# A vision tower on one core: the value sums without zeros and the final product in row halves; the local norm's mean as a 65th column of the output weights, the low token halves on GpSimd

## The chip, the cores and the metric

The kernel runs on 1 core of one Trainium2 chip. The metric is device time in microseconds (us) of one execution. Before the change three runs gave 1078.76 us (median; 1076.36 to 1080.31).

The core has five engines that work side by side, each through its own list in order: TensorE (PE in the rows; its weight loads are PEld), VectorE (DVE), ScalarE (ACT), GpSimd (POOL) and SyncE (SP), which only issues transfers. They wait for each other through semaphores.

## The reference, cut to what matters

Four images of 56 x 56 tokens with 64 channels go through three stages.

```python
# 1. shifted-window attention: 8 heads of 8 channels, windows of 4 x 4 tokens
h = softmax(Q K^T / sqrt(8) + pos_emb[rel] + shift masks) V      # per window and head
h = h @ w2.T + b2
# 2. global attention inside each image, 3136 tokens, one head of 64 channels
n = layernorm(h);  q, k, v = n @ Wq.T, n @ Wk.T, n @ Wv.T
h = h + (softmax(q @ k.T) * 64 ** -0.5) @ v
# 3. experts: one router decision per image, 2 of 8 experts, gelu, layer norm
n = layernorm(h)
h = h + layernorm(sum over the chosen e of w_e * expert_e(n) + n) * gamma + beta
```

`layernorm(h)` is (h - mean) / sqrt(var + 1e-5) over the 64 channels of a token.

## The kernel before

An image is 25 tiles of 128 tokens; five tiles (640 tokens) are a unit, so there are 20 units. The program has three stages, each written as an explicit order for every engine.

**Window stage** (loops `for it in range(UNITS + STAGES)` on every engine). It is a software pipeline of 28 iterations; in iteration `it` an engine does the step of stage s for unit `it - s`. Per iteration:

- TensorE, in this order: transposes the attention output of unit it-4 (L893), queries (L823), transposes the probabilities (L870), keys (L817), transposes finished tokens of unit it-6 (L912 to L915), the output projection (L900), repeats values (L847), weighted values (L884), scores (L859), values (L833).
- ScalarE: the exponential (L684), copies tokens (L689), biases the keys (L677, which overwrites what the head masks of the iteration before read), places the values in four copies (L698, which waits until the weighted values of the unit before last are read), and further copies.
- VectorE: reciprocal of the softmax sums (L1258), the sum of the norm over 64 channels (L1299), the scaled output (L1266), scores plus bias (L1234), the mean (L1306), the low half of the normed tokens (L1273), centring (L1313), the score maximum (L1245), then eight head masks of the keys (L1277, in four pairs) with the norm's square (L1319), sum (L1323) and variance (L1327) between the pairs, and the residual (L1251).
- GpSimd: subtracts the score maximum (L554), the norm's inverse root (L579), scales the tokens (L564), rounds them to f16, the high half (L572), and orders two or three bands of the next image (L548).

The normed tokens are kept as two f16 halves in `xnu`, high (rounded) and low (the rest). The last eight iterations drain the pipeline while the matrices of the global stage are made (`product_max` and its like).

**Global stage.** One list, `global_order`, gives the order of jobs for all engines, and `bank_order` assigns each job one of seven PSUM banks (0 to 3, 5 to 7) by a small table of costs. Jobs: Q makes queries, M a pair of score blocks whose maximum VectorE takes (L1356), T puts the maximum into the queries, E the energies (L1010, whose exponentials ScalarE takes, L748), V adds exp times tokens (L1021) into bank 4, F is the final product of a unit, L a remainder of M. Unit i's sums stand in bank 4 as two row halves: partitions 0 to 63 hold the sums of its first 320 queries, partitions 64 to 127 those of the other 320. `unnorm` (L737) copies both halves into `un`, whose other halves are zero: a [128, 640] array in which half of each column is zero. `finish` (L1000) multiplies five blocks of 128 columns of `un` by `wvx`, [128, 66], and VectorE's `close` (L1381 to L1387) divides by the sum, scales by 64^-0.5 and adds to `h`. F of unit i-1 stands behind the first V of unit i, and the second V behind F; then come three M pairs.

**Expert stage.** Routing, two experts per image, output. The diff doesn't touch it, but the last unit's F, its norm and sums over the last image stand ahead of the router.

## Time and profile before

| | |
|---|---|
| three runs, median | 1078.76 us |
| the profiled execution | 1081.19 us |
| its span, first to last instruction | 1079.4 us |
| PE busy / PEld busy | 994.2 us (92%) / 569.9 us (53%) |
| DVE busy | 755.1 us (70%) |
| ACT busy | 670.2 us (62%) |
| POOL busy | 198.7 us (18%) |
| chain that ended last | PE 71%, DVE 10%, ACT 8%, issue 5% |
| window stage | to about 220.3 us |
| global stage | to about 962 us |

The profile is one execution by the hardware profiler; the 1.8 us between its time and its span lie ahead of the first and behind the last instruction. Busy time of TensorE overstates its work, since matmuls overlap; the chain of waits says what was late. The granted clock of TensorE is in the row PEclk of the page, in tenths of full speed (2.4 GHz).

### The profile page before, as it was taken

What the parts mean: (1) busy time and instruction counts of PE and PEld (TensorE: products, weight loads), DVE (VectorE), ACT (ScalarE), POOL (GpSimd) and SP (SyncE); (2) the same over time, 40 slices, a digit from 0 to 9 for tenths busy, and PEclk for the clock granted to TensorE, in tenths of its full rate; (3) what the DMA queues carried; (4) which work ended last, traced back from release to release, by engine and by line L of the source; (5) the groups of instructions that cost most, each with busy time, mean ns of one, the idle gap of its engine ahead of it and who ended that gap; (6) DMA issues with size and microseconds to landing.
All of it is one profiled execution on the core that took longest, in us unless ns stands there. A gap on an engine that the chain in (4) does not pass through costs nothing.

```text
span 1079.4 us, 24867 instructions
## 1 busy us (share of the span) xinstructions
PE 994.2 (92%) x9835; PEld 569.9 (53%) x9835; DVE 755.1 (70%) x1604; ACT 670.2 (62%) x1468; POOL 198.7 (18%) x266
## 2 busy tenths in 40 slices
PE   4589999659999999999999999999999999999992
PEld 3477777514555555555555555555555555565551
DVE  6489999885767766776677677767776676313774
ACT  3578888405665666566656665666566656744771
POOL 2245544400000000000000000000000000100785
PEclk9899999858999999999999999999999999988996
DMA  9630000000000000000000000000000000001233
GB/s 146 84 44 3 3 3 4 2 1 1 2 1 2 1 1 2 1 1 1 1 1 2 2 1 2 1 2 1 1 2 1 2 1 2 1 2 40 66 84 94
DMA packets 48410, 16.38 MB, mean 15 GB/s; under 512 B 43880, under 2 KB 48040, under 8 KB 48296
## 3 DMA queue, kind: packets, MB, share of 16 engines
q1 hardware_dynamic: 47872, 14.22, 8.2%
q8 instruction: 79, 1.29, 0.5%
q10 hardware_dynamic: 424, 0.58, 0.2%
q14 instruction: 35, 0.29, 0.1%
HBM read 11.51 MB, written 6.49 MB: 17 GB/s over the span
## 4 chain that ended last, share of the span: by engine, by line
PE 71%; DVE 10%; ACT 8%; issue 5%; SPq 2%; POOL 2%; DMA 1%; ACTq 0%; DVEq 0%; POOLq 0%
PE banks L1021 26%; PE bank L1010 19%; PE bank L970 5%; ACT scr L748 5%; PE banks L1010 3%; DVE scr L1277 3%; PE bank L1098 2%; DVE scr L1356 2%; PE bank L1000 2%; ACT scr L698 2%; PE bank L1087 1%; PE bank L884 1%; ACT scr L728 1%; PE banks L847 1%; PE banks L1087 1%
## 5 line engine op out<-in xcount | busy, mean ns | idle before, releaser
L748 ACT ACTIVATE scr<-bank,sc 128x320 f32<-128x320 f32 x861 | 387.6, 551 | 153.3 <-PE bank L1010 152.8
L1356 DVE TENSOR_REDUCE scr<-bank 128x1 f32<-128x512 f32 x513 | 321.7, 683 | 109.2 <-PE bank L970 93.0
L1021 PE MATMUL banks<-scr,xv 128*64 128x320 f32 x2000 | 316.4, 443 | 0.0
L1010 PE MATMUL bank<-scr,xt 128*128 128x320 f16 x1722 | 272.3, 301 | 1.7 <-DVE scr L1367 1.4
L1010 PEld LDWEIGHTS bank<-scr,xt 128*128 128x128 f16 x1722 | 160.2, 98 | 100.6 <-DVE scr L1356 18.4
L1021 PEld LDWEIGHTS banks<-scr,xv 128*64 128x64 f32 x2000 | 124.6, 136 | 124.0 <-ACT scr L748 32.8
L579 POOL TENSOR_TENSOR ln_s<-ln_s,nhalf 128x5 f32<-128x5 f32 x50 | 59.8, 1196 | 706.6 <-DVE ln_s L1149 624.6
L970 PE MATMUL bank<-xt,scr 64*128 64x512 f16 x513 | 95.4, 391 | 8.3 <-DVE scr L1356 5.3
L748 ACT ACTIVATE scr<-banks,sc 128x320 f32<-128x320 f32 x139 | 76.6, 551 | 20.1 <-PE banks L1010 20.1
L1277 DVE TENSOR_SCALAR scr<-scr,cs 128x320 f32<-128x320 f32 x160 | 72.1, 497 | 1.6 <-ACT scr L677 1.6
L1356 DVE TENSOR_REDUCE scr<-banks 128x1 f32<-128x512 f32 x87 | 59.4, 683 | 16.6 <-PE bank L970 16.5
L970 PEld LDWEIGHTS bank<-xt,scr 64*128 64x128 f16 x513 | 25.4, 94 | 74.2 <-ACT scr L748 55.5
L1010 PE MATMUL banks<-scr,xt 128*128 128x320 f16 x278 | 61.2, 302 | 0.0
L698 ACT ACTIVATE scr<-banks 32x640 f32<-32x640 f32 x80 | 55.4, 693 | 8.6 <-PE bank L884 7.1
L1381 DVE RECIPROCAL scr<-bank 128x5 f32<-128x5 f32 x17 | 3.3, 195 | 73.7 <-PE bank L1000 73.7
L728 ACT ACTIVATE scr<-bank 128x320 f16<-128x320 f32 x34 | 13.8, 437 | 56.6 <-PE bank L959 56.6
L737 ACT ACTIVATE scr<-banks 64x320 f32<-64x320 f32 x40 | 17.3, 432 | 40.9 <-PE banks L1021 40.4
L970 PE MATMUL banks<-xt,scr 64*128 64x512 f16 x87 | 34.2, 393 | 1.7 <-DVE scr L1356 1.2
L777 ACT ACTIVATE scr<-bank,scr 128x320 f32<-128x320 f32 x40 | 21.3, 532 | 21.5 <-PE banks L1087 21.5
L1010 PEld LDWEIGHTS banks<-scr,xt 128*128 128x128 f16 x278 | 26.2, 98 | 15.5 <-issue 2.9
L554 POOL TENSOR_TENSOR scr<-scr 128x640 f32<-128x640 f32 x20 | 25.8, 1288 | 46.2 <-DVE scr L1245 46.1
L859 PE MATMUL bank<-scr 128*32 128x128 f32 x800 | 27.9, 275 | 6.4 <-issue 6.1
(217 smaller groups left out, 1236.1 us busy)
## 6 DMA issues: line engine op xcount, KB each, us to landing
scr<-in_x SPq DMA_DIRECT2D x6, 756.0 KB, 8.8
tokens<-scr SPq DMA_DIRECT2D x20, 160.0 KB, 2.0
out<-tokens SPq DMA_DIRECT2D x52, 56.0 KB
scr<-in_experts SPq DMA_DIRECT2D x8, 129.0 KB, 2.1
scr<-in_x SPq DMA_DIRECT2D x2, 476.0 KB, 7.9
scr<-in_x SPq DMA_DIRECT2D x2, 280.0 KB, 6.1
cs<-in_cst ACTq DMA_DIRECT2D x1, 342.0 KB, 4.4
wt<-in_wts SPq DMA_DIRECT2D x1, 297.5 KB, 4.1
```

What stands on the lines that cost most here:

```text
L554: g.tensor_tensor(s, s, bc(mx.rearrange("p (n o) -> p n o", o=1), [128, UT * NH, WT]), ALU.subtract).then_inc(S["scores_shifted"], 1)
L579: g.tensor_tensor(y, var, nhalf[:, :], ALU.pow).then_inc(S["root_ready"], 1)
L698: a.activation(vb[u % 2][r, :, 16 * q:16 * q + 16].rearrange("p (i n) c -> p i n c", i=2), two[r, :].rearrange("p (i n) -> p i n", i=2)[:, ...
L728: a.activation(qh[i % 3][:, HF * hf:HF * hf + HF], out_bank("Q", i, hf)[:, 0:HF], ACT.Copy).then_inc(S["query_high"], 1)
L748: a.activation(p32[g % NP][:, HF * hf:HF * hf + HF], out_bank("E", i, k, hf)[:, 0:HF], ACT.Exp, scale=sc[:, 1:2]).then_inc(S["exp_ready"], 1)
L859: l = t.matmul(bank[5 + tt // 4][32 * q:32 * q + 32, tt % 4 * 128:tt % 4 * 128 + 128], qb[u % 2][:, p, :], km[:, p, :, :], start=True, sto ...
L970: t.matmul(pair[side][:, 0:KC], qh[i % 3][r, tt * 128:tt * 128 + 128], xt[r, c0:c0 + KC], start=True, stop=True).then_inc(S["job_computed" ...
L1000: l = t.matmul(bk_[:, 66 * j:66 * j + 66], un[:, 128 * j:128 * j + 128], wvx[:, :], start=True, stop=True)
L1010: l = t.matmul(bk_[:, 0:HF], xt[:, kt * 128:kt * 128 + 128], q[i % 3][:, HF * hf:HF * hf + HF], start=j == 0, stop=j == 1)
L1021: l = t.matmul(bank[4][64 * hf:64 * hf + 64, 0:HF], xv[:, kt, :], p32[s % NP][:, HF * hf:HF * hf + HF], start=k == 0, stop=k == TILES - 1)
L1277: v.tensor_scalar(km[:, :, hh, :], halves(kk), cs[:, C_HEAD + hh:C_HEAD + hh + 1], None, ALU.mult).then_inc(S["key_head_masked"], 1)
L1356: v.tensor_reduce(mxk[i % 2][:, n // NKC, k:k + 1], out_bank("M", i, n, side)[:, 0:KC], AX.X, ALU.max).then_inc(S["job_used"], 1)
```

## The change

Three edits.

1. **Value sums without zeros.** `un` becomes [128, 320], the two row halves of bank 4 side by side as they are; one copy fills it, and it is no longer cleared. `finish` multiplies the halves by themselves: six matmuls with 64 rows, in three pairs of a lower (rows 0 to 63) and an upper one (rows 64 to 127), into two banks, `lower` (tiles 0 to 2) and `upper` (tiles 3 and 4). `close` handles the upper bank, then the lower one. The factor 64^-0.5 moves into `wvx`. F now takes two banks, so the costs of F in `bank_order` change, and by them the bank of nearly every job; the order of the jobs doesn't.
2. **The mean as a column.** Each half of the window stage's output weights gets a 65th column, the mean of its 64 columns, made once at the start. The projection (130 instead of 128 columns) then gives each token's mean, and VectorE adds the bias's mean (`b2m`) to it. The norm's sum and scaling go.
3. **Low halves on GpSimd.** `low_tokens` leaves VectorE and follows the high half on GpSimd.

```diff
-        un = cut(UTOK)
+        un = cut(HF)
...
-        WRITES = {"E": 2, "M": 2, "L": 1, "Q": 1, "T": 1, "F": 1, "V": 0}
+        WRITES = {"E": 2, "M": 2, "L": 1, "Q": 1, "T": 1, "F": 2, "V": 0}
...
-                            k = 5
+                            k = (5, 7)[part]
...
                 g.wait_ge(S["tokens_high"], u + 1)
+                g.tensor_tensor(xnu[:, :, C:C + 63], xvu, xnu[:, :, 0:63], ALU.subtract).then_inc(S["tokens_normed"], 1)
+                g.wait_ge(S["tokens_normed"], u + 1)
...
-                for hf in range(2):
-                    r = slice(64 * hf, 64 * hf + 64)
-                    a.activation(un[r, HF * hf:HF * hf + HF], bank[4][r, 0:HF], ACT.Copy).then_inc(S["sums_copied"], 1)
+                a.activation(un, bank[4][:, 0:HF], ACT.Copy).then_inc(S["sums_copied"], 1)
...
             def finish(i):
-                t.wait_ge(S["sums_copied"], 2 * i + 2)
-                bk_ = freed("F", i, 0)
-                for j in range(UT):
-                    l = t.matmul(bk_[:, 66 * j:66 * j + 66], un[:, 128 * j:128 * j + 128], wvx[:, :], start=True, stop=True)
-                l.then_inc(S["job_computed"], 1)
+                t.wait_ge(S["sums_copied"], i + 1)
+                upper, lower = (freed("F", i, 0, part) for part in range(2))
+                lo, hi = slice(0, 64), slice(64, 128)
+                t.matmul(lower[:, 0:66], un[lo, 0:128], wvx[lo, :], start=True, stop=True)
+                t.matmul(upper[:, 0:66], un[hi, 64:192], wvx[hi, :], start=True, stop=True)
+                t.matmul(lower[:, 66:132], un[lo, 128:256], wvx[lo, :], start=True, stop=True)
+                t.matmul(upper[:, 66:132], un[hi, 192:HF], wvx[hi, :], start=True, stop=True).then_inc(S["job_computed"], 1)
+                t.matmul(lower[lo, 132:198], un[lo, 256:HF], wvx[lo, :], start=True, stop=True)
+                t.matmul(lower[hi, 132:198], un[hi, 0:64], wvx[hi, :], start=True, stop=True).then_inc(S["job_computed"], 1)
...
             def product_max():
-                v.wait_ge(S["band_ordered"], 3 * NW)
-                ch(v.memset(un, 0.0))
...
             def residual(u):
-                v.tensor_tensor(hu, bank[7][:, 0:UT * C].rearrange("p (t c) -> p t c", c=C),
+                pr = bank[7][:, 0:UT * WO].rearrange("p (t c) -> p t c", c=WO)
+                v.tensor_scalar(m_.rearrange("p (t o) -> p t o", o=1), pr[:, :, C:WO], b2m, None, ALU.add).then_inc(S["means_ready"], 1)
+                v.tensor_tensor(hu, pr[:, :, 0:C],
...
-                    summed = ch.mark(v.tensor_reduce(s_, hu, AX.X, ALU.add))
...
-                    meant = ch.mark(v.tensor_scalar(m_, s_, 1.0 / C, None, ALU.mult))
-                if ux is not None:
-                    low_tokens(ux)
...
             def close(i):
-                ch(v.reciprocal(rd.rearrange("p (t o) -> p t o", o=1), pr[:, :, 64:65]))
-                ch(v.tensor_scalar(rd, rd, float(C) ** -0.5, None, ALU.mult))
-                l = v.tensor_tensor(a3_, pr[:, :, 0:C], bc(rd.rearrange("p (t o) -> p t o", o=1), [128, UT, C]), ALU.mult)
-                l.then_inc(S["job_used"], 1)
+                rd3 = rd.rearrange("p (t o) -> p t o", o=1)
+                for part, tt, n in ((0, 3, 2), (1, 0, 3)):
+                    v.wait_ge(S["job_computed"], job_of["F", i, 0, part] + 1)
+                    pr = out_bank("F", i, 0, part)[:, 0:66 * n].rearrange("p (t c) -> p t c", c=66)
+                    ch(v.reciprocal(rd3[:, tt:tt + n, :], pr[:, :, 64:65]))
+                    v.tensor_tensor(a3_[:, tt:tt + n, :], pr[:, :, 0:C], bc(rd3[:, tt:tt + n, :], [128, n, C]), ALU.mult).then_inc(S["job_used"], 1)
```

TensorE at a unit's border in the global stage, between its first and second V, before:

```order
L1021 MATMUL banks<-scr,xv 64x320 x2
L1000 MATMUL bank<-wvx,scr 128x66 x5
L1021 MATMUL banks<-scr,xv 64x320 x2
L970 MATMUL bank<-xt,scr 128x512 x3
L970 MATMUL banks<-xt,scr 128x512
```

and of the change (V is L1032 there, M is L977):

```order
L1032 MATMUL banks<-scr,xv 64x320 x2
L1007 MATMUL bank<-wvx,scr 128x66
L1008 MATMUL bank<-wvx,scr 128x66
L1009 MATMUL bank<-wvx,scr 128x66
L1010 MATMUL bank<-wvx,scr 128x66
L1011 MATMUL bank<-wvx,scr 64x66
L1012 MATMUL bank<-wvx,scr 64x66
L1032 MATMUL banks<-scr,xv 64x320 x2
L977 MATMUL bank<-xt,scr 128x512 x3
L977 MATMUL banks<-xt,scr 128x512
```

The place of F stays; five matmuls over all rows became six over half of them.

VectorE in an iteration of the window stage, from one residual to the first head masks, before:

```order
L1251 TENSOR_TENSOR h<-bank,wt 128x320
L1258 RECIPROCAL scr<-bank 128x40
L1299 TENSOR_REDUCE ln_s<-h 128x5
L1266 TENSOR_TENSOR scr<-bank,scr 128x320
L1234 TENSOR_TENSOR scr<-bank,bias 128x512
L1234 TENSOR_TENSOR scr<-bank,bias 128x128
L1306 TENSOR_SCALAR ln_s<-ln_s 128x5
L1273 TENSOR_TENSOR scr<-xv,scr 128x5x63
L1313 TENSOR_TENSOR ln_c<-h,ln_s 128x320
L1245 TENSOR_REDUCE scr<-scr 128x40
L1277 TENSOR_SCALAR scr<-scr,cs 128x20x16 x2
```

and of the change (L1266 is the mean, L1267 the residual, L1317 the centring, L1259 the maximum, L1287 the masks):

```order
L1266 TENSOR_SCALAR ln_s<-bank,wt 128x5
L1267 TENSOR_TENSOR h<-bank,wt 128x320
L1274 RECIPROCAL scr<-bank 128x40
L1282 TENSOR_TENSOR scr<-bank,scr 128x320
L1248 TENSOR_TENSOR scr<-bank,bias 128x512
L1248 TENSOR_TENSOR scr<-bank,bias 128x128
L1317 TENSOR_TENSOR ln_c<-h,ln_s 128x320
L1259 TENSOR_REDUCE scr<-scr 128x40
L1287 TENSOR_SCALAR scr<-scr,cs 128x20x16 x2
```

Sum, scaling and low half are gone; centring follows the biased scores directly, and the mean stands ahead of the residual.

GpSimd in the same iteration of the change, from the inverse root to the subtraction of the next maximum (L579 is the new low half):

```order
L586 TENSOR_TENSOR ln_s<-ln_s,nhalf 128x5
L569 TENSOR_TENSOR xv<-ln_c,ln_s 128x5x63
L577 CAST scr<-xv 128x5x63
L579 TENSOR_TENSOR scr<-xv,scr 128x5x63
L553 COPY xw<-scr 128x112 x3
L559 TENSOR_TENSOR scr<-scr 128x640
```

The low half stands between the high half and the band copies; the rest is as before.

## Rows read from the trace of the kernel before

**Rows 1.** Stretches: from:to, length, busy (count) of PE PEld DVE ACT POOL, clock, DMA

```profile
72.50:192.50 120.00, 112.81 (x2771) 92.46 (x2775) 115.99 (x295) 105.51 (x183) 62.48 (x91) 1.00 0.01 3
250.00:959.00 709.00, 705.60 (x5095) 369.61 (x5091) 483.18 (x940) 453.75 (x1065) 38.77 (x38) 1.00 0.00 1
```

**Rows 2.** The chain that ended last, 250 to 940 us, shares by line

```profile
by line: PE banks L1021 38.9%; PE bank L1010 27.7%; ACT scr L748 8.4%; PE bank L970 8.3%; PE banks L1010 4.4%; issue 3.0%; PE bank L1000 2.9%; ACT scr L728 1.7%; PE banks L970 1.5%; PE bank L959 1.1%; PE bank L991 0.6%; PE banks L1000 0.5%;
```

**Rows 3.** Timeline at a unit's border: start, length, engine, line, count, idle before

```profile
499.61 0.89 ACT L737 ACTIVATE scr<-banks 64x320 f32<-64x320 f32 x2 [2.11 <-PE banks L1021]
...
503.02 1.33 PE L1000 MATMUL banks<-wvx,scr 128*128 128x66 f32 x10
504.28 0.76 PE L1021 MATMUL banks<-scr,xv 128*64 128x320 f32 x4
504.38 0.20 DVE L1381 RECIPROCAL scr<-banks 128x5 f32<-128x5 f32 x1 [3.31 <-PE banks L1000]
...
504.82 0.49 DVE L1383 TENSOR_TENSOR scr<-banks,scr 128x320 f32<-128x320 f32 x1
```

**Rows 4.** Timeline in the expert stage: matmul pairs on row halves (64*128, 64*64)

```profile
1012.52 0.33 PE L1111 MATMUL bank<-cs,scr 64*64 64x64 f32 x4
...
1012.78 0.18 PEld L1087 LDWEIGHTS bank<-scr 64*128 64x128 f32 x1
...
1012.79 0.18 PEld L1087 LDWEIGHTS banks<-scr 64*128 64x128 f32 x1
...
1012.89 0.19 PEld L1087 LDWEIGHTS bank<-scr 64*128 64x128 f32 x1
```

**Rows 5.** Groups by line, whole program: a ScalarE copy of 128x320 from PSUM

```profile
L728 ACT ACTIVATE scr<-bank 128x320 f16<-128x320 f32 x34 | 13.8, 437 | 56.6 <-PE bank L959 56.6
```

**Rows 6.** Groups of VectorE, 72.5 to 192.5 us: busy us, mean ns, idle before

```profile
L1273 DVE TENSOR_TENSOR scr<-xv,scr 128x315 f16<-128x315 f32 x14 | 6.7, 480 | 0.0
...
L1299 DVE TENSOR_REDUCE ln_s<-h 128x5 f32<-128x320 f32 x14 | 5.9, 425 | 0.0
...
L1306 DVE TENSOR_SCALAR ln_s<-ln_s 128x5 f32<-128x5 f32 x14 | 2.6, 187 | 0.0
```

**Rows 7.** Timeline, ScalarE and TensorE over one iteration of the window stage

```profile
156.64 1.51 PE L884 MATMUL bank<-scr 128*32 128x72 f32 x80
...
158.10 0.53 ACT L677 ACTIVATE scr<-bank,wt 128x320 f32<-128x320 f32 x1 [0.46 <-DVE scr L1277]
...
158.53 2.84 ACT L698 ACTIVATE scr<-banks 32x640 f32<-32x640 f32 x4
...
164.83 1.51 PE L884 MATMUL bank<-scr 128*32 128x72 f32 x80
...
166.73 0.68 ACT L698 ACTIVATE scr<-banks 32x640 f32<-32x640 f32 x1
```

**Rows 8.** Timeline, GpSimd and VectorE in an iteration with band copies

```profile
134.27 0.45 POOL L572 CAST scr<-xv 128x315 f16<-128x315 f32 x1
...
135.40 0.56 DVE L1313 TENSOR_TENSOR ln_c<-h,ln_s 128x320 f32<-128x320 f32 x1
...
136.62 1.69 DVE L1277 TENSOR_SCALAR scr<-scr,cs 128x320 f32<-128x320 f32 x2
136.84 1.28 POOL L554 TENSOR_TENSOR scr<-scr 128x640 f32<-128x640 f32 x1 [0.73 <-DVE scr L1245]
```

**Rows 9.** Timeline as the window stage drains: a tiny VectorE operation beside GpSimd

```profile
204.52 0.72 POOL L564 TENSOR_TENSOR xv<-ln_c,ln_s 128x315 f32<-128x315 f32 x1
204.72 0.54 DVE L1180 TENSOR_TENSOR wvx<-cs 128x2 f32<-128x2 f32 x1
```

**Rows 10.** The chain that ended last, 203 to 221 us: start, length, what

```profile
205.98 0.60 DVE scr L1184
...
212.99 0.49 DVE ln_c L1313
...
217.83 0.50 DVE scr L1273
```

**Rows 11.** The same chain behind the last V

```profile
959.94 1.33 PE bank L1000 x10
```

More of the change, by code:

```diff
@@ L77, in constants @@
     return c
-W_Q, W_K, W_V, W_O, W_BV, W_B2, W_POS, W_BQ, W_BK = 0, 128, 256, 384, 512, 513, 577, 593, 594
-W_END = 595
+W_Q, W_K, W_V, W_O, W_BV, W_B2, W_POS, W_BQ, W_BK = 0, 128, 256, 384, 514, 515, 580, 596, 597
+W_END = 598
+WO = C + 1
 X_W1, X_W2, X_B2, X_B1, X_B2T = 0, NF, NF + C, NF + 2 * C, NF + 2 * C + 1
@@ L113, in vit_tower @@
         nhalf = sb("nhalf", [128, UT])
-        wqb, wkb, wvb, w2b = (wt[:, c:c + 128] for c in (W_Q, W_K, W_V, W_O))
+        wqb, wkb, wvb = (wt[:, c:c + 128] for c in (W_Q, W_K, W_V))
+        w2b = wt[:, W_O:W_O + 2 * WO]
         bqc, bkc = wt[:, W_BQ:W_BQ + 1], wt[:, W_BK:W_BK + 1]
         bvc, b2r = wt[0:C, W_BV:W_BV + 1], wt[:, W_B2:W_B2 + C]
+        b2m = wt[:, W_B2 + C:W_B2 + C + 1]
         bqs = sb("bqs", [128, 1])
@@ L234, in vit_tower @@
             "residual_ready",
+            "output_mean_ready",
+            "means_ready",
             "variance_ready",
@@ L383, in bank_order @@
                     if i >= 1:
-                        act = max(act, step_end[i - 1, TILES - 1] + 100) + 910
+                        act = max(act, step_end[i - 1, TILES - 1] + 100) + 455
                         sums[i - 1] = act + HANDOVER_NS
@@ L396, in bank_order @@
                         if (kind, i) == ("F", UNITS - 1):
-                            k = 5
+                            k = (5, 7)[part]
                         ready = max(wait, free[k])
-                    if kind == "M" and part == 1:
+                    if kind in ("M", "F") and part == 1:
                         pe = max(pe, ready)
@@ L426, in bank_order @@
                     else:
-                        dve, end = start + 1490, start + 930
+                        dve, end = start + (500, 1110)[part], start + (500, 580)[part]
                     free[k] = end + HANDOVER_NS
@@ L898, in project @@
                 t.wait_ge(S["win_out_t_copied"], u + 1)
+                if u == 0:
+                    t.wait_ge(S["output_mean_ready"], 1)
                 for j in range(3):
-                    l = t.matmul(bank[7][:, 128 * j:128 * j + 128], ots[:, 128 * j:128 * j + 128], w2b, start=True, stop=True)
+                    l = t.matmul(bank[7][:, 2 * WO * j:2 * WO * j + 2 * WO], ots[:, 128 * j:128 * j + 128], w2b, start=True, stop=True)
                 l.then_inc(S["projection_ready"], 1)
@@ L1017, in values @@
                 if k == 0 and i >= 1:
-                    t.wait_ge(S["sums_copied"], 2 * i)
+                    t.wait_ge(S["sums_copied"], i)
                 t.wait_ge(S["exp_ready"], 2 * s + 2)
@@ L1178, in product_max @@
                 v.wait_ge(S["glob_products_ready"], 2)
-                ch(v.tensor_copy(wvx[:, 0:64], bank[5][:, 128:192]))
+                ch(v.tensor_scalar(wvx[:, 0:64], bank[5][:, 128:192], float(C) ** -0.5, None, ALU.mult))
                 ch(v.tensor_tensor(wvx[:, 64:66], cs[:, C_ID + 63:C_ID + 65], cs[:, C_ID + 127:C_ID + 129], ALU.add))
@@ L1218, in _ @@
             v.wait_ge(S["win_weights_loaded"], NW1)
+            w2m = w2b.rearrange("p (n c) -> p n c", c=WO)
+            ch(v.tensor_reduce(w2m[:, :, C:WO], w2m[:, :, 0:C], AX.X, ALU.add))
+            v.tensor_scalar(w2m[:, :, C:WO], w2m[:, :, C:WO], 1.0 / C, None, ALU.mult).then_inc(S["output_mean_ready"], 1)
             v.wait_ge(S["value_bias_projected"], 1)
-            v.tensor_tensor(b2r, bank[7][:, 0:C], b2r, ALU.add).then_inc(S["residual_ready"], 1)
+            ch(v.tensor_tensor(b2r, bank[7][:, 0:C], b2r, ALU.add))
+            ch(v.tensor_reduce(b2m, b2r, AX.X, ALU.add))
+            v.tensor_scalar(b2m, b2m, 1.0 / C, None, ALU.mult).then_inc(S["residual_ready"], 1)
             def biased_scores(u):
@@ L1267, in normed_out @@
                                 bc(rden.rearrange("p (t h o) -> p t h o", h=NH, o=1), [128, UT, NH, 8]), ALU.mult).then_inc(S["win_out_picked"], 1)
-            def low_tokens(u):
-                v.wait_ge(S["tokens_high"], u + 1)
-                xvu = xv[:, unit_tiles(u), 0:63]
-                v.tensor_tensor(xnu[:, :, C:C + 63], xvu, xnu[:, :, 0:63], ALU.subtract).then_inc(S["tokens_normed"], 1)
             def head_key(u, hh):
@@ L1281, in _ @@
             for it in range(UNITS + STAGES):
-                uo, us, ul, ux, uk = (unit_of(it, z) for z in (4, 2, 5, 6, 1))
+                uo, us, ul, uk = (unit_of(it, z) for z in (4, 2, 5, 1))
                 def masks(h0):
@@ L1304, in _ @@
                 if ul is not None:
-                    ch.done(summed)
-                    meant = ch.mark(v.tensor_scalar(m_, s_, 1.0 / C, None, ALU.mult))
-                if ux is not None:
-                    low_tokens(ux)
-                if ul is not None:
-                    ch.done(meant)
+                    v.wait_ge(S["residual_ready"], ul + 2)
+                    v.wait_ge(S["means_ready"], ul + 1)
                     if ul >= 1:
@@ L1532 @@
         r = slice(64 * hf, 64 * hf + 64)
-        for c, m in ((W_Q, w1[:, 0]), (W_K, w1[:, 1]), (W_O, a["L0_tok_w2"])):
+        for c, m in ((W_Q, w1[:, 0]), (W_K, w1[:, 1])):
             wts[r, c + 64 * hf:c + 64 * hf + 64] = m.T
+        wts[r, W_O + WO * hf:W_O + WO * hf + C] = a["L0_tok_w2"].T
         wts[r, W_BQ], wts[r, W_BK] = b1[:, 0], b1[:, 1]
```

9 lines of the change are left out of this document (3 added, 6 removed).

## The prediction

> **What bounds the kernel now.** I read the stretches first. The window stage in its steady part, 72.5 to 192.5 us, has VectorE busy 116.0 of 120 us, TensorE 112.8 and ScalarE 105.5 at full clock; the global stage, 250 to 959 us, has TensorE busy 705.6 of 709 us, VectorE 483 and ScalarE 454 [rows 1]. So the same saving on VectorE can be worth much in the first and little in the second. The chain of waits then says which engine was late: in the global stage some 84% of it are TensorE's matmuls, ScalarE has 10%, VectorE does not appear, and the final product L1000 stands in it with 2.9% and 0.5% [rows 2], that is 3.4% of 690 us or 23 us. The timeline at a unit's border shows F as 1.26 us of TensorE, from 503.02 to the next V at 504.28, with VectorE idle for 3.31 us ahead of it and ScalarE 2.11 us ahead of its copy [rows 3].
>
> In the window stage no single engine is the bound, which the reader sees when he follows one iteration around [rows 7]. The value copies L698 start at 158.53; the weighted values L884, which close TensorE's part of that iteration, end at 164.83 + 1.51 = 166.34; the next copies need just these and start at 166.73. Nothing of VectorE is inside these 7.81 us. VectorE enters only through the 0.39 us behind them: the key copy L677 stands ahead of L698 on ScalarE and waits for the last head mask (idle "<-DVE scr L1277"). If it did not, a handover of some 0.1 us would be left, so about 0.3 us of that 8.2 us iteration belong to VectorE. Over the 14 iterations of the stretch that is an upper bound near 4 us, whatever VectorE is relieved of.
>
> **Part 1, F on TensorE.** Before, ten steps of load and matmul (two for each fp32 product) take 1.26 us, 0.126 us each, for only 66 columns moved: the loads of 128 columns are the price [rows 3]. The nearest rows for half the rows are in the expert stage: two products on the two row halves put their first loads at 1012.78 and 1012.79 and the second at 1012.89, so a step of the pair took 0.11 us for both [rows 4]. Pairs one and two of the new F are then 4 steps of 0.126 us, 0.50 us. The third pair has 64 x 64 tiles; four steps of such a pair, from 1012.52 to 1012.79, took 0.27 us with two tiles side by side [rows 4]. Sum 0.77 us, saving 0.49. The upper bound is a third pair that costs two steps of half width, 0.13, saving 0.63; the lower one is that row halves load in turn, 8 x 0.126 + 0.27 = 1.28 us, saving nothing. I take 0.55, since the 0.126 also carries F's two borders with V, which come once. F lies on the chain in each unit: 20 x 0.55 = 11.0 us.
>
> The rule that speaks against this is in the Trainium skill, "TensorE: Matmul & The Clock Gate", section "LDWEIGHTS (loading the stationary operand)": the time goes by the columns of the weights, and fewer rows make a load no shorter. By it alone, with loads in turn, F would be 1.28 us. The same page, "The mechanism", lets loads overlap where their row groups differ. The pair at 1012.78 fits the second sentence, but its matmuls move 320 columns and could hide a load that came second.
>
> **Part 1, ScalarE and VectorE.** The two copies of 64 partitions take 0.89 us [rows 3]; one of 128 x 320 should take what L728 does, 0.44 [rows 5]. From 499.6 on TensorE works on energies and the first V until F at 503.02, and the copy is done at 500.5, so the 0.45 us are covered 19 times. At the very end nothing covers them: F follows the last copy [rows 11], one saving of 0.45. The closing on VectorE, 0.20 + 0.17 + 0.49 [rows 3], becomes two reciprocals of 0.20 and two products that share the 192 and 128 columns (together between 0.49 and 0.98; 0.65 taken): about 0.2 us longer, but it starts some 0.5 us earlier and VectorE was idle. No cost.
>
> What is new is the second bank. F and the three M pairs behind it want eight banks of seven, so the last M waits until `upper` or `lower` is read. F would start at 503.0; `upper` is ready near 503.8 and read near 504.4, `lower` near 505.0; with V at 503.7 the third M comes near 504.8. I see at most 0.1 us, and put it at nothing; without that cover it is rival C.
>
> **Part 2 and 3, the steady window stage.** VectorE loses 0.43 + 0.19 + 0.48 us per iteration [rows 6] and gains a small operation on 5 columns of the kind of L1306, 0.19 at most: net 0.9 us. Only the part behind the biased scores (L1306 and L1273, which together hold the centring up by about 0.53 us, their starts being closer than their lengths) can bring the masks forward; the sum L1299 lay beside the scores on TensorE. And the low half now runs on GpSimd at the wrong moment. The cast ends at 134.72 [rows 8]; the low half, of the size of L564's 0.72 [rows 9], would run from 134.8 to 135.5. The centring, now free to start at 135.40 - 0.53 = 134.9, reads two tiles from SBUF. What that means shows where the stage drains: an operation on 2 columns beside L564 took 0.54 us and ended at 205.26, just behind L564 at 205.24 [rows 9]. So the centring would wait until 135.5 and end near 135.9; before, it ended at 135.96 [rows 8]. The 0.53 us are gone.
>
> The Trainium skill, "SBUF — State Buffer", section "Who interferes with whom", says the same as a rule: a tensor_tensor with both inputs in SBUF and GpSimd's reads exclude each other for the whole instruction. The trace agrees with 0.54 us for 2 columns.
>
> Where the scores came late on TensorE, the low half is over by then, and up to 0.5 us are won. Against this the band copies come 0.8 us later on GpSimd, and with them the subtraction L554, which holds the first pair of masks (1.69 us, of which L554's 1.28 is the cause [rows 8]). Bounds: 4 us won (all of VectorE's share), or 0.3 us lost in each of the 14 iterations, 4 us. I take 1 us won, nearer to nothing, since the one row that decides shows the gain taken away. The 65th column is two columns more on 120 matmuls of 128: nothing.
>
> **The drain, 192.5 to 220.3 us.** Here one unit's norm is a single chain. The clearing of `un` goes, 0.60 us on the chain [rows 10]. The last centring at 212.99 stood behind the low half of the unit before, which waited for GpSimd; now it needs only the scaled tokens, one cast (0.45 us) and a half operation earlier, about 0.9. The last low half moves from VectorE (0.50 at 217.83) to GpSimd at some 0.72: 0.2 lost. Sum 1.3 won; between 0.5, if the exclusion delays more steps, and 2.4.
>
> **Sum.** 11.0 + 0.45 + 1 + 1.3 = 13.7 us off the profiled execution's 1081.2 (span 1079.4 and 1.8 around it). That execution is 2.4 us above the median of the three runs, 1078.8; what a median will show is 1078.8 - 13.7 = 1065.
>
> **The rivals.**
> A. Row halves load in turn. For it: F is bound by loads, and no row shows a load-bound pair of full width. Against: the pair at 1012.78. The 11 us go, 2.7 stay: 1076.
> B. The window stage falls back on its ring. For it: VectorE has 0.9 us less. Against: the exclusion [rows 9]. 4 instead of 1, and 2.4 instead of 1.3 in the drain: 1061. More is not to be had, since the 7.81 us hold no VectorE.
> C. The eighth bank. If `lower` is read only after the whole closing, the third M waits some 0.6 us, the energies behind it for VectorE's maxima some 0.4, and TensorE works in order: 1.0 us in each unit, 20 in all against 13.7 won: 1085. It decides from 0.7 us per unit. Against: VectorE idle 3.31 us ahead of F [rows 3].
> D. The later L554 costs the full 0.3 us per iteration: 5 us more than my sum, 1070.
>
> **Chances.** The forecast 0.58, A 0.15, B 0.12, C 0.06, D 0.09. From no change a measurement can tell about 0.5%, 5.4 us here. Faster by more than that holds for the forecast, B, D and a part of A: 0.82; within it most of A: 0.12; slower C: 0.06. The range from 1059 to 1075 takes in B and D and the forecast with F's saving between 0.3 and 0.63 us, and leaves out C and most of A.
>
> **What would show it.** F at a unit's border from its first matmul to the next V: 0.65 to 0.8 us if I am right, 1.28 by A. M and energies behind F without idle time before them; if TensorE there waits for VectorE's closing, C. In the window stage a centring of about 1 us recorded length that ends with GpSimd's low half, and L698 still 0.2 us or more behind L884; a plain 0.48 us centring would be B. The window stage should end near 218, the global stage be 11 us shorter. A window stage shorter by over 6 us, or a unit that is not shorter by 0.4 to 0.65 us, would prove the sum wrong.

## The result and the profile after

The changed kernel took 1065.37 us (median of 4 runs, 1061.97 to 1066.27) beside 1078.68 us for the one before on the same chip; the ratio is 0.9871, 95% interval 0.9847 to 0.9895. The forecast was 1065, range 1059 to 1075. The profiled execution took 1065.69 us with a span of 1063.9, so 15.5 us less than the profiled one of before, 2.2 more than the medians differ by.

First the same two kinds of stretch as in [rows 1], steady window stage and global stage (from:to, length, busy time and count of PE, PEld, DVE, ACT, POOL, granted clock, DMA share, GB/s):

```profile
72.50:192.50 120.00, 113.37 (x2890) 93.99 (x2883) 111.66 (x272) 107.06 (x185) 74.23 (x106) 1.00 0.01 4
247.00:947.00 700.00, 696.72 (x5127) 362.93 (x5125) 483.83 (x959) 445.48 (x1045) 38.80 (x38) 1.00 0.01 1
```

VectorE lost 4.3 us of the 120, GpSimd took 11.7. The global stage is bounded as before: TensorE busy 99.5% at full clock. What became shorter there is F, which shows in the chain of the same 690 us as [rows 2]: its old line held 3.4%, its new ones (L1007, L1011, L1009 among the twelve largest) 2.3%.

```profile
by line: PE banks L1032 39.6%; PE bank L1021 28.3%; PE bank L977 8.4%; ACT scr L753 8.4%; PE banks L1021 4.7%; issue 3.0%; ACT scr L735 1.7%; PE banks L977 1.5%; PE bank L966 1.0%; PE bank L1007 1.0%; PE bank L1011 0.7%; PE bank L1009 0.6%;
```

The timeline at a unit's border, against [rows 3] (start, length, engine, line, count):

```profile
497.17 0.32 PE L1007 MATMUL bank<-wvx,scr 64*128 64x66 f32 x1
497.17 0.32 PE L1008 MATMUL bank<-wvx,scr 64*128 64x66 f32 x1
497.33 0.27 PE L1007 MATMUL bank<-wvx,scr 64*128 64x66 f32 x1
...
497.44 0.27 PE L1009 MATMUL bank<-wvx,scr 64*128 64x66 f32 x1
...
497.55 0.27 PE L1009 MATMUL bank<-wvx,scr 64*128 64x66 f32 x1
...
497.76 0.27 PE L1011 MATMUL bank<-wvx,scr 64*64 64x66 f32 x1
...
497.87 0.22 PE L1011 MATMUL bank<-wvx,scr 64*64 64x66 f32 x1
...
498.02 0.76 PE L1032 MATMUL banks<-scr,xv 128*64 128x320 f32 x4
```

Lower and upper half start within 10 ns of each other. From first step to the next V F takes 0.85 us (0.857 in the mean over the borders) where it took 1.26. The steps follow at 0.16, 0.11 and 0.11, then 0.21 to the tiles of 64 x 64, 0.11 and 0.15. The unit, from F to F in the mean of 18, went from 35.87 to 35.46 us: 0.41 less, F's whole saving and nothing else.

In the window stage the low half and the centring, against [rows 8]:

```profile
133.75 0.45 POOL L577 CAST scr<-xv 128x315 f16<-128x315 f32 x1
134.28 0.79 POOL L579 TENSOR_TENSOR scr<-xv,scr 128x315 f16<-128x315 f32 x1
134.34 1.07 DVE L1317 TENSOR_TENSOR ln_c<-h,ln_s 128x320 f32<-128x320 f32 x1
```

The centring comes second, stands until GpSimd is done at 135.07 and needs another 0.34 us. Over the stretch its mean is 688 ns, where the same instruction had 532. The ring, against [rows 7]:

```profile
156.52 1.51 PE L889 MATMUL bank<-scr 128*32 128x72 f32 x80
...
157.82 0.53 ACT L684 ACTIVATE scr<-bank,wt 128x320 f32<-128x320 f32 x1 [0.31 <-DVE scr L1287]
158.25 2.84 ACT L705 ACTIVATE scr<-banks 32x640 f32<-32x640 f32 x4
```

L705 starts 0.22 us behind the weighted values, before 0.38. Taken over twelve iterations at full clock (value copies from iteration 8 to 20) that wait was 0.42 us in the mean and is 0.19; the way from there to the end of the weighted values is 8.2 us in both. The stretch took 102.86 us and takes 100.77. The first queries of the global stage start at 217.11 (220.26 before).

At the end, the last copy of the value sums, F, and GpSimd's last addition:

```profile
947.80 0.44 ACT L742 ACTIVATE scr<-banks 128x320 f32<-128x320 f32 x1 [0.94 <-PE banks L1032]
...
948.29 0.32 PE L1007 MATMUL bank<-wvx,scr 64*128 64x66 f32 x1 [0.54 <-ACT scr L742]
...
955.13 0.86 POOL L619 TENSOR_TENSOR h<-h,ber 128x320 f32<-128x320 f32 x1 [0.80 <-DVE xw L1166]
```

From the copy to that addition 7.33 us; in the trace of before, in the next fence, 8.40:

```profile
959.00 0.89 ACT L737 ACTIVATE scr<-banks 64x320 f32<-64x320 f32 x2 [0.94 <-PE banks L1021]
...
967.40 0.86 POOL L612 TENSOR_TENSOR h<-h,ber 128x320 f32<-128x320 f32 x1 [0.81 <-DVE xw L1155]
```

### The profile page after: what moved, and what is told of

It reads as the page before. It is cut to its first block, busy times and chain, and to the rows that moved or that the text cites. A ratio compares the mean times of both kernels' runs of the same rounds, so it can differ in the third digit from the quotient of the medians.

```text
span 1063.9 us, 24930 instructions
## 1 busy us (share of the span) xinstructions
PE 981.6 (92%) x9875; PEld 560.6 (53%) x9875; DVE 747.3 (70%) x1587; ACT 661.7 (62%) x1448; POOL 214.7 (20%) x286
## 4 chain that ended last, share of the span: by engine, by line
PE 75%; ACT 9%; DVE 5%; issue 5%; POOL 2%; SPq 2%; DMA 1%; ACTq 0%; POOLq 0%; DVEq 0%
PE banks L1032 26%; PE bank L1021 19%; PE bank L977 6%; ACT scr L753 5%; PE banks L1021 3%; PE bank L1109 2%; ACT scr L705 2%; PE bank L889 2%; DVE scr L1360 2%; PE banks L852 2%; PE bank L1098 1%; PE bank L1054 1%; DVE scr L1287 1%; ACT scr L735 1%; PE banks L1098 1%
## 5 line engine op out<-in xcount | busy, mean ns | idle before, releaser
L1032 PE MATMUL banks<-scr,xv 128*64 128x320 f32 x2000 | 316.3, 443 | 0.0
L1032 PEld LDWEIGHTS banks<-scr,xv 128*64 128x64 f32 x2000 | 124.6, 136 | 124.0 <-ACT scr L753 32.8
L977 PE MATMUL bank<-xt,scr 64*128 64x512 f16 x514 | 95.3, 391 | 8.8 <-DVE scr L1360 5.3
L753 ACT ACTIVATE scr<-banks,sc 128x320 f32<-128x320 f32 x146 | 80.2, 549 | 22.6 <-PE banks L1021 22.5
L1287 DVE TENSOR_SCALAR scr<-scr,cs 128x320 f32<-128x320 f32 x160 | 72.0, 496 | 1.3 <-ACT scr L684 1.3
L1021 PE MATMUL banks<-scr,xt 128*128 128x320 f16 x292 | 64.2, 302 | 0.0
L977 PEld LDWEIGHTS bank<-xt,scr 64*128 64x128 f16 x514 | 25.3, 94 | 73.6 <-ACT scr L753 55.3
L705 ACT ACTIVATE scr<-banks 32x640 f32<-32x640 f32 x80 | 55.5, 694 | 9.1 <-PE bank L889 7.6
L1387 DVE RECIPROCAL scr<-bank 128x3 f32<-128x3 f32 (+1 forms) x39 | 6.6, 170 | 67.3 <-PE bank L1010 67.3
L977 PE MATMUL banks<-xt,scr 64*128 64x512 f16 x86 | 33.8, 394 | 1.2 <-DVE scr L1360 1.2
L619 POOL TENSOR_TENSOR h<-h,ber 128x320 f32<-128x320 f32 x20 | 17.3, 864 | 85.1 <-DVE xw L1166 85.1
L889 PE MATMUL bank<-scr 128*32 128x72 f32 x1600 | 32.0, 231 | 2.4 <-issue 2.4
L742 ACT ACTIVATE scr<-banks 128x320 f32<-128x320 f32 x20 | 8.7, 437 | 40.4 <-PE banks L1032 40.4
```

What stands on the lines that cost most here:

```text
L705: a.activation(vb[u % 2][r, :, 16 * q:16 * q + 16].rearrange("p (i n) c -> p i n c", i=2), two[r, :].rearrange("p (i n) -> p i n", i=2)[:, ...
L753: a.activation(p32[g % NP][:, HF * hf:HF * hf + HF], out_bank("E", i, k, hf)[:, 0:HF], ACT.Exp, scale=sc[:, 1:2]).then_inc(S["exp_ready"], 1)
L889: l = t.matmul(bank[0][32 * q:32 * q + 32, tt * (C + NH):(tt + 1) * (C + NH)], pts[:, p, WT * w:WT * w + 2 * WT], vb[u % 2][:, w0 + w, :], ...
L977: t.matmul(pair[side][:, 0:KC], qh[i % 3][r, tt * 128:tt * 128 + 128], xt[r, c0:c0 + KC], start=True, stop=True).then_inc(S["job_computed" ...
L1021: l = t.matmul(bk_[:, 0:HF], xt[:, kt * 128:kt * 128 + 128], q[i % 3][:, HF * hf:HF * hf + HF], start=j == 0, stop=j == 1)
L1032: l = t.matmul(bank[4][64 * hf:64 * hf + 64, 0:HF], xv[:, kt, :], p32[s % NP][:, HF * hf:HF * hf + HF], start=k == 0, stop=k == TILES - 1)
```

## The experiments

Each was timed beside the kernel before on the same chip.

| kernel | median us | ratio to before, 95% |
|---|---|---|
| part 1 alone (f_only) | 1067.4 | 0.9884, 0.9858 to 0.9910 |
| part 2 alone (mean_only) | 1078.1 | 1.0002, 0.9987 to 1.0017 |
| part 3 alone (low_only) | 1078.9 | 1.0006, 0.9990 to 1.0021 |
| parts 1 and 2 (mean_low_dve) | 1065.8 | 0.9875, 0.9854 to 0.9896 |
| F in the order lo, lo, hi, hi (f_in_turn) | 1065.2 | 0.9885, 0.9857 to 0.9914 |
| middle tile whole (f_whole) | 1068.1 | 0.9901, 0.9873 to 0.9930 |
| middle tile first (third_first) | 1064.3 | 0.9870, 0.9842 to 0.9898 |
| low half behind the band copies (low_last) | 1065.2 | 0.9873, 0.9849 to 0.9898 |
| F on one row half (f_one_half) | 1072.4 | 0.9955, 0.9938 to 0.9972 |
| late closing (late_close) | 1061.8 | 0.9848, 0.9818 to 0.9878 |
| changed kernel again (after_again) | 1065.4 | 0.9878, 0.9860 to 0.9896 |
| late closing again (late_close_again) | 1064.2 | 0.9871, 0.9852 to 0.9890 |

### Which part moved the time

The kernel before with part 1 alone, with part 2 alone, with part 3 alone, and the changed kernel without part 3. The hunks are those of the change; without part 3 the old order on VectorE is back:

```diff
                     part = biased_scores(us)
+                if ux is not None:
+                    low_tokens(ux)
```

> Part 1 alone on the kernel before (value sums without zeros, F in row halves; window stage's norm as before). Theory: all that F gives is read at a unit's border, 1.26 - 0.85 = 0.41 us in each of 20 units, 8.2 us, with 0.45 for the copy at the end and 0.6 for the clearing that goes: 1078.7 - 9.3 = 1069.4 us (1068 to 1071). The rest of the end, some 3 us less in the one profile of the changed kernel, is then the place of the clock's dips in that execution and not this part. Rival: the end is shorter through the change itself, 1066.5 us, and its span from the last V is 116.5 us here too, not near 120. Second rival: the window stage gave more than its 3 us and F less; then 1072 or above.

> Part 2 alone on the kernel before: the mean as a 65th column, low half still on VectorE ahead of the centring, F as before. Theory: the centring still stands behind the low half, which waits for GpSimd's cast, so of the 0.43 + 0.19 - 0.21 = 0.41 us less on VectorE only what lies behind the weighted values counts: the value copies from iteration 8 to 20 take 102.9 us less 1 to 2, the whole 1077.5 us (1076 to 1079). Rival: the mean was the whole of what the window stage gained: steady stage 100.8 us (2.1 less), drain 2 us less, the whole 1075.5 or below.

> Part 3 alone on the kernel before: the low halves on GpSimd, mean as before, F as before. Theory of the exclusion: the centring now waits for GpSimd's low half where it waited behind VectorE's, a centring of 0.7 to 1.1 us recorded, and nothing is gained in the steady stage: value copies from iteration 8 to 20 102.9 us (within 0.7), drain 0.5 less, the whole 1078 us (1077 to 1079.5). Rival: 0.48 us less on VectorE is 0.48 us less on the ring in each of 12 iterations: 97 to 100 us, the whole 1073 to 1075. Second rival: the later band copies and subtraction cost 0.3 us in each iteration: 106 us, the whole 1082.

> The changed kernel without part 3: low halves back on VectorE, ahead of the centring. Theory of the exclusion: in the steady stage GpSimd's low half holds the centring up as long as VectorE's own did, so the value copies from iteration 8 to 20 take 100.8 us within 0.7; in the drain the last centring stands behind a low half again, 0.9 us, less 0.2 that the last low half is shorter: 1065.4 + 0.7 = 1066 us (1065 to 1067.5). Rival: the low half on GpSimd is what the steady stage gained: 102.9 us and 1068 us or above.

Part 1 is nearly all of it. Its F takes 0.857 us at the border and its unit 35.46 us, as in the changed kernel. It came out 2 us below what was expected, and its end, 115.4 us from the last V on (116.5 in the profile of the changed kernel, 120.9 before), was on the side of the rival. So a part of the shorter end is the change (below).

Parts 2 and 3 alone are no difference that can be told; their whole times, and that of parts 1 and 2, lie in the ranges of the theories. What parts 2 and 3 add to part 1 is also too small for these times: 0.9884 for part 1 against 0.9871 and 0.9878 for all three parts is 0.6 to 1.4 us, with intervals of 2 to 3 us to either side. It can be read from the traces alone. The wait of the value copies behind the weighted values is 0.37 us in the mean with part 1 alone, 0.43 with part 3 alone, 0.31 with part 2, 0.31 with parts 1 and 2, and 0.19 to 0.29 (mean 0.24) in the eight executions that have all parts in this place. From iteration 8 to 20 it is 103.9 and 102.9 us without parts 2 and 3, 102.8 with 2 alone, 103.1 with 3 alone, 102.2 with parts 1 and 2, and 101.3 in the mean of those eight. Two executions of one code lie up to 2 us apart here, so of single executions only the wait is read. For this stretch the theory for part 3 held (102.9); that for part 2 (1 to 2 us less than 102.9) did not, and parts 1 and 2 came between theory (100.8) and rival (102.9).

Part 3 alone showed where the exclusion goes when the centring is not the one that comes second. The timeline of that kernel:

```profile
126.39 0.79 POOL L574 TENSOR_TENSOR scr<-xv,scr 128x315 f16<-128x315 f32 x1
126.58 0.62 DVE L1308 TENSOR_SCALAR ln_s<-ln_s 128x5 f32<-128x5 f32 x1
127.23 0.49 DVE L1313 TENSOR_TENSOR ln_c<-h,ln_s 128x320 f32<-128x320 f32 x1
```

The mean's multiplication of 5 columns, 0.19 us in [rows 6], now took 0.62 (0.55 in the mean over the stretch) and ended with GpSimd's low half; the centring behind it was a plain 0.49, not the 0.7 to 1.1 expected. Either way VectorE stands until GpSimd is done.

### Is it the halves side by side

```diff
                 t.matmul(lower[:, 0:66], un[lo, 0:128], wvx[lo, :], start=True, stop=True)
+                t.matmul(lower[:, 66:132], un[lo, 128:256], wvx[lo, :], start=True, stop=True)
                 t.matmul(upper[:, 0:66], un[hi, 64:192], wvx[hi, :], start=True, stop=True)
-                t.matmul(lower[:, 66:132], un[lo, 128:256], wvx[lo, :], start=True, stop=True)
```

> The changed kernel with F's first four products in another order: both of the lower rows, then both of the upper (lo, lo, hi, hi where it was lo, hi, lo, hi); nothing else. Theory (a row half's load and product run beside the other half's, which is what F's 0.41 us are): three of the four meetings of a lower and an upper step are lost at 0.11 us each, F goes from 0.85 to 1.15-1.2 us at the border, 20 x 0.33 = 6.6 us: 1072 us (1070 to 1073.5). Rival (64 rows are a cheaper load by themselves, or the steps are short for another reason, and the order doesn't matter): 1065.4, within 1 us, F 0.85.

The time is the rival's, 1065.2 us, and F 0.863. But the rows show that the order of the program did not set the order of the work. L1007 and L1008 are the lower half's two products, L1009 and L1010 the upper half's:

```profile
496.85 0.32 PE L1007 MATMUL bank<-wvx,scr 64*128 64x66 f32 x1
496.87 0.32 PE L1009 MATMUL bank<-wvx,scr 64*128 64x66 f32 x1
...
497.12 0.27 PE L1008 MATMUL bank<-wvx,scr 64*128 64x66 f32 x1
497.14 0.27 PE L1010 MATMUL bank<-wvx,scr 64*128 64x66 f32 x1
```

L1009, third in the program, started 0.25 us ahead of L1008, second in it. Each half took its own next product. So this run could not tell the theories apart, and the next one put all six products on the lower rows:

```diff
-                t.matmul(upper[:, 0:66], un[hi, 64:192], wvx[hi, :], start=True, stop=True)
+                t.matmul(upper[:, 0:66], un[lo, 64:192], wvx[lo, :], start=True, stop=True)
...
-                t.matmul(lower[hi, 132:198], un[hi, 0:64], wvx[hi, :], start=True, stop=True).then_inc(S["job_computed"], 1)
+                t.matmul(lower[hi, 132:198], un[lo, 0:64], wvx[lo, :], start=True, stop=True).then_inc(S["job_computed"], 1)
```

> The changed kernel with all six products of F taken from the lower 64 rows (the upper half's sums are left out of the output, the counts and shapes of TensorE's work stay). Asks what the order lo, lo, hi, hi left open, since there the upper products started 13 ns behind the lower ones all the same. Theory (two row halves run side by side, each step 0.11 us; on one half they must follow one another): the four products of the pairs take 8 steps, 0.45 us more, and the two of 64 x 64 up to 0.1 more: F 1.3 to 1.4 us, 20 x 0.5 = 10 us, 1075.5 us (1073 to 1077). Rival (a load of 64 rows costs half of one of 128): F 0.85 to 0.95, 1065.4 to 1067.

```profile
498.83 0.43 PE L1007 MATMUL bank<-wvx,scr 64*128 64x66 f32 x2
499.11 0.38 PE L1008 MATMUL bank<-wvx,scr 64*128 64x66 f32 x2
499.33 0.38 PE L1009 MATMUL bank<-wvx,scr 64*128 64x66 f32 x2
499.55 0.38 PE L1010 MATMUL bank<-wvx,scr 64*128 64x66 f32 x2
499.87 0.27 PE L1011 MATMUL bank<-wvx,scr 64*64 64x66 f32 x1
499.87 0.27 PE L1012 MATMUL bank<-wvx,scr 64*64 64x66 f32 x1
...
500.13 0.76 PE L1032 MATMUL banks<-scr,xv 128*64 128x320 f32 x4
```

F is 1.30 us, each product of 64 rows takes two steps of 0.11 as one of 128 rows did, and the unit 35.90 us, where it is 35.46 with the halves side by side and 35.87 before: F's gain is gone. The 0.44 us are four steps, those of the two pairs; the two tiles of 64 x 64 lie on different columns and still start together at 499.87. F is in the theory's range, the whole 0.6 us below it, on a chip where the kernel before took 1077.0. By the ratios the loss is 0.8% or 9 us (20 x 0.44 = 8.8); by the medians, on another chip, 7. The gain is the overlap alone. The Trainium skill, "TensorE: Matmul & The Clock Gate", section "LDWEIGHTS (loading the stationary operand)", has it that fewer rows do not shorten a load; these steps of 0.11 us agree.

Whether it is the load that takes the 0.11 us is not shown. The steps of the 64 x 64 tiles, with half the columns of weights, took 0.11 as well (497.76 to 497.87 in the changed kernel). In the same trace 40 steps with 64 columns of weights and a single moving column, where F has 66, follow each other at 0.06:

```profile
949.52 2.47 PE L1064 MATMUL banks<-ones,xw 128*64 128x1 f32 x40
```

### Where F's 0.1 us more went

```diff
-                t.matmul(lower[lo, 132:198], un[lo, 256:HF], wvx[lo, :], start=True, stop=True)
-                t.matmul(lower[hi, 132:198], un[hi, 0:64], wvx[hi, :], start=True, stop=True).then_inc(S["job_computed"], 1)
+                t.matmul(lower[:, 132:198], un[:, 256:384], wvx[:, :], start=True, stop=True).then_inc(S["job_computed"], 1)
```

(with two copies into the old layout and zeros in 128 of its columns), and the same two products of 64 x 64 unchanged but ahead of the pairs:

> The changed kernel with the zeros back for the middle tile alone: value sums copied in two halves as before, the first two pairs in row halves, the middle tile as one product of 128 rows (128 x 66) instead of two of 64 x 64. Theory (0.2 us lie between the last step of the pairs and the first of the 64 x 64 tiles, where other steps are 0.11 apart: the change of the tile's columns costs 0.1): F 0.77 us, 1.6 us less in 20 units, against 0.45 for the second copy at the end and 0.2 for the small clearing: 1064.4 us (1063 to 1066). Rival (any change of the tiles' rows or columns costs the 0.1): F 0.85 to 0.9, 1066 to 1067.

> The changed kernel with F's middle tile (the two of 64 x 64) ahead of the two pairs, and in each pair the upper half first. Theory (the 0.2 us gap belongs to the change between tiles of 64 and 128 columns, and V's are tiles of 64 columns): the gap ahead of the middle tile goes, one between it and the pairs comes, and the pairs meet V: F between 0.75 and 0.9 us, 1063.5 to 1066.5, no difference that can be told. Rival (the eighth bank is what counts: the upper half is now done 0.2 us later and the closing starts later): TensorE waits behind F for a bank, 0.3 us or more in each unit, 1071 or above.

The middle tile whole, where L1013 is that product:

```profile
500.01 0.27 PE L1011 MATMUL banks<-wvx,scr 64*128 64x66 f32 x1
...
500.22 0.44 PE L1013 MATMUL banks<-wvx,scr 128*128 128x66 f32 x2
500.59 0.76 PE L1033 MATMUL banks<-scr,xv 128*64 128x320 f32 x4
```

0.21 us ahead of a tile of 128 rows, as ahead of one of 64 columns; F 0.96 us and 1068.1, the rival's side and a little beyond it. With the middle tile first the pairs come 0.16 us behind it (496.22 to 496.38) and V 0.21 behind the pairs, F again 0.857: the gap moves and stays. Wherever rows or columns of the tile change, 0.15 to 0.21 us stand where steps of one shape are 0.11 apart: some 0.05 to 0.1 us each time. The Trainium skill, "TensorEngine Tiling (Array Packing)", "Key Properties", says that a change of the tiling mode drains TensorE; the rows agree, at 0.05 to 0.1 us.

### Does the exclusion cost, and does the eighth bank

GpSimd's low half behind the band copies of the next iteration instead of ahead of them:

```diff
                         for wi in range(3 * s_, min(NW, 3 * s_ + 3)):
                             order(b, wi)
+                u = unit_of(it, 6)
+                if u is not None:
+                    low_half(u)
```

> The changed kernel with GpSimd's low half behind the band copies of the next iteration instead of ahead of them. Theory (the wait of the value copies behind the weighted values is 0.19 us in the mean now, 0.1 of it a handover, so TensorE and ScalarE's ring is the bound): the centring is a plain 0.48 us and the masks come up to 0.5 us earlier, but the value copies from iteration 8 to 20 gain 1 us at most; drain within 0.5; the whole 1064.5 us (1063.5 to 1066). Rival (the exclusion's 0.5 us still stand on the path): 12 to 14 x 0.4, 1060.

1065.2 us, as expected; the wait is 0.24 us. The centring is 0.54 us in this iteration, but the first masks take the exclusion in its place, 2.25 us for the two that took 1.69 in [rows 8]. Over the stretch the centring's mean is still 640 ns (688 in the changed kernel, 532 before), so the run did not take the exclusion away but moved it, and only in part:

```profile
135.29 0.54 DVE L1324 TENSOR_TENSOR ln_c<-h,ln_s 128x320 f32<-128x320 f32 x1
...
136.40 0.79 POOL L583 TENSOR_TENSOR scr<-xv,scr 128x315 f16<-128x315 f32 x1
...
136.48 2.25 DVE L1294 TENSOR_SCALAR scr<-scr,cs 128x320 f32<-128x320 f32 x2
```

The bank, with a copy ahead of the first reciprocal:

```diff
+                    if part == 0:
+                        ch(v.tensor_copy(a3_, h[:, unit_tiles(i), :]))
                     ch(v.reciprocal(rd3[:, tt:tt + n, :], pr[:, :, 64:65]))
```

> The changed kernel with a copy of 128 x 320 on VectorE (about 0.4 us, its output written over right behind) between the wait for F's upper half and the first reciprocal; nothing is left out. Asks how far the eighth bank is from being a wait. Theory (the third M pair comes at 499.16 in the trace, the closing has read both banks at 498.86 and needs 0.06 to hand over, so 0.24 us are to spare; 0.4 later is 0.15 to 0.2 over): 20 x 0.15 to 0.2 = 3 to 4 us, 1069 us (1067.5 to 1070.5), TensorE idle ahead of M or V behind F. Rival (V and energies between fill the gap, or the bank that M takes is another): 1065.4 within 1 us. Second rival (what is late there is kept by VectorE's maxima for the whole unit): 0.4 us or more in each unit, 1073 or above.

```profile
495.69 0.82 PE L977 MATMUL bank<-xt,scr 64*128 64x512 f16 x5
495.83 0.36 DVE L1390 TENSOR_TENSOR scr<-bank,scr 128x192 f32<-128x192 f32 x1
...
496.14 0.38 PE L977 MATMUL banks<-xt,scr 64*128 64x512 f16 x1
496.23 0.49 DVE L1393 TENSOR_TENSOR h<-h,scr 128x320 f32<-128x320 f32 x1
```

The third M pair comes 0.45 us behind the first although the closing is 0.36 later and reads `lower` until 496.19: no wait, the first rival. The pair that starts at 496.14 doesn't need `lower`, so the theory took the wrong bank, and these 0.36 us at least are free. The 3.5 us that it came out ahead lie in its trace where the copy does nothing: the first F comes at 280.66 (283.53 in the changed kernel), and from the last V on 115.4 us pass (116.5). Of the 2.9 us up to the first F, 1.5 stand between the first queries and it, where TensorE was granted 1.2 GHz for 34.1 us and not 37.5. So both kernels were run once more on one chip:

> The changed kernel once more, beside the late closing on the same chip, since that one came out 3.5 us faster without a cause that its trace shows (F 0.857 us and units of 35.15 us, as here). Theory (the 3.5 us are the place of the clock's dips and the chip): ratio to the kernel before within 0.2% of the late closing's; window stage from the first value copies to the first queries between 195 and 200 us and the end behind the last V between 115 and 116.5. Rival (the copy itself helps): this one 0.985 to 0.989, the late closing lower by 0.2% or more again.

> The late closing once more, on the same chip as the changed kernel. Theory (nothing is gained by it): ratio within 0.2% of the changed kernel's. Rival (the copy on VectorE spreads something that TensorE or ScalarE waits for): 0.2% or more below it again, and a unit shorter than the changed kernel's by 0.1 us or more.

0.9878 and 0.9871, units of 35.46 us in both: nothing that can be told is gained by the copy, and most of the 3.5 us was spread. The end of the changed kernel was 118.4 us this time, not the 115 to 116.5 expected. No version beats the changed kernel by more than that spread.

## Why the prediction came out right

**F.** Right in mechanism and too large: 0.41 us per unit, not 0.55, so 8.2 us, not 11.0. The third pair took 0.26 us as read from [rows 4]; pairs one and two took 0.59, not 0.50, since the change to the tiles of 64 x 64 costs 0.1. The choice of 0.55 over the 0.49 of the sum, for borders "which come once", went the wrong way: a new border was added. That "the loads of 128 columns are the price" is not shown either (above); that the halves share a step does not hang on it. Rival A is out, by F's 0.85 us and by the run on one half. Rival C is out: from 250 to 940 us TensorE waits 3.0 us in all ahead of M, for ScalarE, before, after and with the closing 0.36 us later, and never for the closing.

**The copy and the closing.** The copy is 0.44 us, 0.45 less, as costed. What was put at nothing is the closing at the very end: reciprocal to sum, two products of 0.29 and 0.36 and no scaling, and the last addition on GpSimd is reached 1.07 us sooner, of which the copy is 0.45 and F 0.41; the rest, 0.2, is the closing.

**The steady window stage.** 1 us was taken, 2.1 was measured between iterations 8 and 20, and about 0.18 us in each by the mean waits (0.42 and 0.37 against 0.24), 2.2 in twelve. The step "the gain taken away" by the exclusion held only for the centring. What failed is its conclusion: mean (0.31) and low half (0.43) each left the wait nearly as it was, and both together took it half-way down to the handover of 0.1. The truth lies between forecast and rival B; the bound of 0.3 us per iteration stood, as the ring of 7.8 us and more never became shorter. Rival D is out: L705 does not start later.

**The drain.** From the value copies of the last unit to the first queries 27.8 us became 25.0. Here the clock differs in the rows: before, TensorE was granted 1.2 GHz from 202.1 to 205.5, which the weighted values show, here those of the last two units:

```profile
197.12 1.53 PE L884 MATMUL bank<-scr 128*32 128x72 f32 x80
...
203.95 2.22 PE L884 MATMUL bank<-scr 128*32 128x72 f32 x80
```

Where the clock fell there with all parts, the drain took 26.1 and 26.5 us, against 27.8 for the kernel before, 27.5 with part 1 alone and 27.1 with parts 1 and 2 (26.7 with the low half behind the band copies). At 2.4 GHz in that place it took 24.8 to 25.1 in six executions with all parts and 26.3 and 26.4 with part 2 or part 3 alone. In the means that is 1.3 to 1.4 us at either clock, near the 1.3 of the sum, though three of the four kernels compared had one of the parts already and the kernel before has no execution at 2.4 GHz there.

**The end.** Beyond the 1.07 us, the profiled execution of before lost some 3 us to the clock that the two other executions with the old F do not have. From about the last V to the end, with length and, third from the right, mean granted clock, one fence for before and one each for part 2 alone, part 1 alone and the changed kernel again:

```profile
958.60:1079.40 120.80, 97.70 (x708) 54.06 (x704) 67.66 (x172) 56.01 (x127) 62.51 (x60) 0.87 0.26 64
```

```profile
958.50:1076.30 117.80, 94.86 (x708) 53.16 (x704) 67.66 (x172) 55.79 (x127) 62.51 (x60) 0.91 0.27 65
```

```profile
950.40:1065.90 115.50, 92.97 (x712) 51.17 (x706) 67.34 (x173) 55.55 (x126) 61.91 (x60) 0.91 0.27 67
```

```profile
946.60:1065.00 118.40, 95.77 (x710) 52.51 (x706) 67.63 (x173) 55.58 (x126) 62.48 (x60) 0.88 0.26 65
```

The same code differs by 3 us with its clock, and at the same clock F's new form is 2.3 us shorter, 1.07 of which have their rows. All three kernels with the old F fell to 1.2 GHz 4.1 to 4.7 us behind the last V and stayed there for 6.8 us, the kernel before a second time, 21.8 us behind it, for another 6.8. Those with the new F fell at changing places and some for only 3.4 us; the changed kernel again fell twice, for 3.4 and 6.8. Whether the shorter idle time there (the warming matmuls start 4.6 us behind the last V, not 6.0 to 6.5) is the reason stays open. The run on one half fits it, in one execution: with F at 1.30 us they start at 5.85, the clock fell 4.0 us behind the last V for 6.8 us, and the end took 120.2 us.

**The sum.** 8.2 for F, 0.65 for copy and closing, 2.1 and 1.4 for the window stage make 12.35 of the 13.3 us by which the medians differ; the last 1 us is put down to the end, as what remains. The profiled ends differ by more than the rows' 1.07, 118.9 us in the mean of three executions with the old F against 116.1 in ten with F in row halves, but single ones are spread by 3 us. By part, the rows give part 1 its 8.2, 0.65, that 1 us and up to 0.6 for the clearing, 10.5 in all; its median lies 10.9 below the 1078.3 of the kernel before on its chip. The forecast of 13.7 met it because F, 2.8 too large, was made up by a window stage 1.2 and an end 1.2 too small. F's mechanism and the exclusion held, the conclusion for the window stage did not, and the agreement to 0.4 us is luck. (TensorE's lines in [rows 2] add up to 86%, not 84; nothing hangs on it.)

## What to carry to other kernels

Small matmuls can gain by row halves because two halves load and compute side by side (F 0.86 us, all on one half 1.30); count the steps per half, and add 0.05 to 0.1 us for each change of the tile's shape, the way out included. Work moved to GpSimd is not free for VectorE: see which VectorE instruction comes second beside it, and read the gain from the wait it should shorten, not from VectorE's busy time. Two savings on an engine that is nearly off the path can each do little to that wait and together more, and the whole time may be too coarse to show either.
